# Feed-forward first layer: the inner dimension split 128 + 64 instead of 96 + 96, the short products of two tiles on two row groups of TensorE

## The chip, the cores and the metric

One core of a Trainium2 chip runs one program. The metric is the device time of one execution in microseconds, the median of several runs. TensorE multiplies a stationary operand (loaded by LDWEIGHTS) with a moving one and writes to PSUM, which has 8 banks of 512 fp32 columns on 128 partitions; VectorE (DVE), ScalarE (ACT) and GpSimd (POOL) do the rest, SyncE starts DMAs.

## The reference, cut to what matters

A small vision tower in fp32: eight images, 3136 tokens of 192 numbers each.

```python
h = _L0_tok_ref(x, ...)                       # convolution, tokens of D = 192
h = h + _L0_attn_ref(_layernorm(h), ...)      # attention over channels
h = h + _L0_ffn_ref(_layernorm(h), ...)       # this change is here
h = h + _L1_attn_ref(_layernorm(h), ...)      # linear attention, 12 heads
h = h + _L1_ffn_ref(_layernorm(h), ...)       # mixture of 16 experts

# inside _L0_ffn_ref, for all tokens but the first six of an image:
patch_out = gelu(patch_tokens @ fc1_w.T + fc1_b) @ fc2_w.T + fc2_b   # 192 -> 768 -> 192
```

The six class tokens of an image take another path (two of five small networks, chosen by a gate).

## The kernel before, in words

Names: D = 192, DH = 96, F = 768, FT = 6 (tiles of 128 of the 768 hidden numbers), T = 112 tokens to a chunk, four chunks to a **quad** (448 tokens), NQ = 7 quads to an image, 8 images, so 56 quads. The program is written by hand for each engine, in the order in which that engine works, with semaphores between them. There is no scheduler: an engine that waits holds up all that stands behind it in its own list.

An fp32 product appears in the trace as two MATMUL records of the same shape, called passes here, each with its own LDWEIGHTS. A transpose appears as one.

For each image the first half (`front`) runs: attention mixing (L462), then the feed-forward layer of the seven quads, then sums for the next layer (L792, L794). In the feed-forward part TensorE's list is, for quad i:

- `fc1_of(i)` (L671 to L683): for each of the six tiles f, two products that add up in PSUM bank 2 + f % 4: stationary 96 x 128 of the weights, moving 96 x 448 of `xT`, for each half of the 192 inputs. So 12 products, 24 passes (L681). Tile 4 writes the bank of tile 0 again and waits until ScalarE has read that (`gelu_done`), tile 5 that of tile 1. Ahead of tile 2 stands a hook `freed()`: for some quads it waits or does other work there.
- `turn_next(i)` (L685): the 8 transposes of the next quad's normalized tokens `xh` into banks 0 and 1 (L454), for which `turn` (L448) waits on `xh_ready` and `xt_ready`.
- in some quads work of the class tokens (L629, L640, L648, L655, L667) and `fill`, small products for the expert routing of the image before (L476).
- `fc2_of(i)` (L689): waits for all six gelus, then 24 products, 48 passes of 192 columns (L701).

The hooks: for quad 0 `results_added` (transposes L571 for the routing of the image before; then, behind fc1, `last_logits`, L579, which waits for the third gelu); for quad 1 `ordered` (waits for `prio`, DVE's L1752, which reads banks 4 and 5); for quad 2 `hidden_read` (waits for `pre`, DVE's L1867, which reads banks 4 and 5); for quad 6 `second_half_read` (with one more `fill`). Quads 0 and 1 of the first image have no work of an image before.

ScalarE's list for quad i: `gelus(i)` (L1230, six gelus of 128 x 448 from PSUM into `hid`, L1237), then `turned_next(i)` (L1240): `xt_out` copies the transposed tokens from banks 0 and 1 to `xT`, one copy of 96 x 448 for each pair of chunks (L1114), then four copies for the routing (L1129). In quad 2 the gelus stand behind two functions for the class tokens, whose tables have to be loaded (L1266, L1268).

`xT` is shared: all other stages read it as two halves of 96 rows. The weights lie in one packed array, loaded by DMA at the start.

Which part of the 128 x 128 array a product uses follows from its shapes in this program: 32 stationary rows take one of four row groups by the partitions at which they lie (`scores`, L907: 32 x 112 stationary operands at partitions 0, 32, 64, 96, each to its own bank), up to 32 stationary columns one of four column groups (L957, L918, L640), anything over 64 the whole array. The names of the arrays are those of the program; `W` stands for all packed weights, `U` for a large shared buffer (hid is in it).

Of the kernel before, what the change touches and what calls it, by code (L numbers as in the profile page):

```python
# [19 lines left out]
ACT = mybir.ActivationFunctionType  # L20
# [5 lines left out]
D = 192  # L26
DH = D // 2
OUTW = IMG // 2
T = 2 * OUTW
L = OUTW * OUTW  # L30
NC = L // T
NQ = NC // 4
# [3 lines left out]
F = 768  # L36
FT = F // 128
# [8 lines left out]
TPASS = 4  # L46
# [20 lines left out]
def pack_plan():  # L67
# [4 lines left out]
        ("temp", DH, 2), ("offblock", DH, DH),  # L72
        ("fc1", DH, 2 * F), ("fc1_b", 128, FT), ("fc2", 128, FT * D), ("fc2_b", T, D),
        ("wqkv", DH, 2 * 3 * D), ("wug", DH, 2 * (D + 2 * HL)), ("wo", DH, 2 * D),
# [33 lines left out]
def build_tower(nc, xin, packed, out, rows, wi, wo_e, nb=B):  # L108
    where, total = pack_columns()
    ctx = ExitStack()  # L110
    with ctx:
        def sb(name, shape, dt=F32):
            return ctx.enter_context(nc.sbuf_tensor(name, shape, dt))
# [5 lines left out]
        PS = ctx.enter_context(nc.psum_tensor("PS", [128, 8, 512], F32))  # L119
# [8 lines left out]
        def spread(ap, axis, n):  # L128
# [7 lines left out]
        halves = {n: w(n).rearrange("p (k n) -> p k n", k=2)  # L136
                  for n in ("wq0", "wk0", "wvT", "wproj", "fc1", "wqkv", "wug", "wo", "router", "atom_in")}
        fc2 = w("fc2").rearrange("p (k n) -> p k n", k=FT)
        ident, tri, ones, zeros = w("ident"), w("tri"), w("ones"), w("zeros")
# [29 lines left out]
        xh = sb("xh", [T, 4, D])  # L169
        xT = sb("xT", [DH, 2, 4, T])  # L170
        bns = sb("bns", [T, 4, 6])
# [270 lines left out]
        def _(pe):  # L442
            mm, tr = nc.tensor.matmul, nc.tensor.transpose
# [152 lines left out]
            def front(b, after=None):  # L596
# [61 lines left out]
                def class_out(half):  # L658
# [10 lines left out]
                    pE.mark(m, "out" if half else "out0")  # L669

                def fc1_of(i, freed=lambda: None):  # L671
                    q = b * (TPASS * NQ) + NQ + i
                    g = b * NQ + i
                    pe.wait_ge(S["xt_ready"], 2 * q + 4)
                    for f in range(FT):
                        if f == 2:
                            freed()
                        if f >= 4:
                            pe.wait_ge(S["gelu_done"], FT * g + f - 3)
                        for k in range(2):  # L680
                            m = mm(PS[:, 2 + f % 4, 0:4 * T], halves["fc1"][:, k, f * 128:(f + 1) * 128],  # L681
                                   xT[:, k, :, :].rearrange("p c t -> p (c t)"), start=k == 0, stop=k == 1)
                        m.then_inc(S["fc1_done"], 1)  # L683

                def turn_next(i):  # L685
                    for p in range(2):
                        turn(b * (TPASS * NQ) + NQ + i + 1, p)

# [410 lines left out]
        def _(act):  # L1099
            A = nc.scalar.activation  # L1100
# [10 lines left out]
            def pair_out(q, p, bk):  # L1111
# [3 lines left out]
                  ACT.Copy).then_inc(S["xt_ready"], 1)  # L1115

            def xt_out(q):

                for p in range(2):
                    pair_out(q, p, p)  # L1120
# [63 lines left out]
            def front(b, after=None):  # L1184
# [40 lines left out]
                deviations(1, aR2, slice(0, 4), "sd0")  # L1225
                xt_out(b * (TPASS * NQ) + NQ)
                act.wait_ge(dC.sem, dC.value(b * NQ + NQ - 1, "keep"))
# [12 lines left out]
                def turned_next(i):  # L1240
                    xt_out(b * (TPASS * NQ) + NQ + i + 1)
                    left(i)
# [1204 lines left out]


def _ktiles(m, size):

    k, n = m.shape
    return np.transpose(m.reshape(k // size, size, n), (1, 0, 2)).reshape(size, -1)


def _packed(a):
# [16 lines left out]
    def lanes(v, n=T):  # L2472
# [16 lines left out]
        "offblock": np.where(heads[:, None] == heads[None, :], 0.0, NEG).astype(np.float32),  # L2489
        "fc1": _ktiles(a["L0_ffn_fc1_w"].T, DH), "fc1_b": a["L0_ffn_fc1_b"].reshape(FT, 128).T,  # L2490
        "fc2": _ktiles(a["L0_ffn_fc2_w"].T, 128), "fc2_b": lanes(a["L0_ffn_fc2_b"]),
# [49 lines left out]
```

## Time and profile before

| | |
|---|---|
| time, median of 3 runs | 5043.79 us (5042.15 to 5044.0) |
| the profiled execution's own time | 5033.31 us |
| its span, first to last instruction | 5031.5 us |
| mean granted TensorE clock over the span | 0.95 |
| TensorE busy / DVE / ScalarE / GpSimd | 90% / 57% / 38% / 31% |
| L681 (first layer), busy | 520.5 us, 1344 passes |
| L701 (second layer), busy | 451.0 us, 2688 passes |

Stretches of the trace are given in us from the span's start. The feed-forward part of the fifth image lies at 3002 to 3145 us. In a timeline row the second number is the time from the first record's start to the last one's end, and a pass's record lasts longer than the time to the next pass, since passes overlap in the pipeline: the next one starts after 0.376 us where a record of 448 columns lasts 0.54 us.

### The profile page before, as it was taken

What the parts mean: (1) busy time and instruction counts of PE and PEld (TensorE: products, weight loads), DVE (VectorE), ACT (ScalarE), POOL (GpSimd) and SP (SyncE); (2) the same over time, 40 slices, a digit from 0 to 9 for tenths busy, and PEclk for the clock granted to TensorE, in tenths of its full rate; (3) what the DMA queues carried; (4) which work ended last, traced back from release to release, by engine and by line L of the source; (5) the groups of instructions that cost most, each with busy time, mean ns of one, the idle gap of its engine ahead of it and who ended that gap; (6) DMA issues with size and microseconds to landing.
All of it is one profiled execution on the core that took longest, in us unless ns stands there. A gap on an engine that the chain in (4) does not pass through costs nothing.

```text
span 5031.5 us, 144203 instructions
## 1 busy us (share of the span) xinstructions
PE 4535.7 (90%) x54006; PEld 3742.5 (74%) x54006; DVE 2866.6 (57%) x8045; ACT 1917.2 (38%) x4338; POOL 1547.7 (31%) x2206
## 2 busy tenths in 40 slices
PE   6989989899989989899998989899998989887698
PEld 6778877787777877788777877788777877676476
DVE  3445665565655665566656665566655665566432
ACT  1333453344424443344433453344433444354111
POOL 0123332233213322333223331233222332243344
PEclk8989999999999999999999999999998999998799
DMA  4001001010110001010110002000011001000233
GB/s 152 22 10 30 18 27 47 25 28 6 52 30 25 23 16 58 20 29 10 44 38 25 23 1 69 23 25 14 29 44 30 28 1 60 23 2 4 88 103 84
DMA packets 124744, 174.43 MB, mean 35 GB/s; under 512 B 6565, under 2 KB 116258, under 8 KB 122018
## 3 DMA queue, kind: packets, MB, share of 16 engines
q1 hardware_dynamic: 117794, 155.18, 10.2%
q0 software_dynamic: 6528, 13.51, 0.9%
q8 instruction: 278, 4.55, 0.4%
q14 instruction: 144, 1.18, 0.1%
HBM read 123.45 MB, written 45.23 MB: 34 GB/s over the span
## 4 chain that ended last, share of the span: by engine, by line
PE 60%; issue 22%; POOL 7%; DVE 7%; ACT 3%; DMA 1%; POOLq 0%; DVEq 0%; ACTq 0%; SPq 0%
PE PS L681 9%; PE PS L701 8%; PE PS L462 6%; PE PS L486 5%; PE PS L1073 3%; PE PS L957 3%; PE PS L907 3%; PE PS L939 3%; PE PS L1083 2%; PE PS L454 2%; POOL U L2344 2%; POOL qk L2305 2%; PE PS L842 2%; POOL U L2348 2%; PE PS L792 1%
## 5 line engine op out<-in xcount | busy, mean ns | idle before, releaser
L681 PE MATMUL PS<-xT,W 96*128 96x448 f32 x1344 | 520.5, 541 | 11.2 <-ACT U L1237 5.8
L2063 DVE TENSOR_TENSOR U<-PS,cq 112x384 f32<-112x384 f32 x448 | 184.0, 452 | 519.6 <-PE PS L957 518.9
L486 PE MATMUL PS<-W,xs 128*112 128x192 f32 x2240 | 435.5, 347 | 47.4 <-issue 20.8
L701 PE MATMUL PS<-W,U 128*112 128x192 f32 x2688 | 451.0, 327 | 0.7 <-ACT U L1237 0.7
L701 PEld LDWEIGHTS PS<-W,U 128*112 128x112 f32 x2688 | 433.6, 177 | 3.5 <-ACT U L1237 1.8
L2052 DVE TENSOR_TENSOR U<-PS,W 112x336 f32<-112x336 f32 x896 | 392.6, 499 | 76.4 <-PE PS L907 67.2
L486 PEld LDWEIGHTS PS<-W,xs 128*112 128x112 f32 x2240 | 381.6, 188 | 69.1 <-issue 29.9
L681 PEld LDWEIGHTS PS<-xT,W 96*128 96x128 f32 x1344 | 251.1, 190 | 242.6 <-issue 219.6
L1237 ACT ACTIVATE U<-PS,W 128x448 f32<-128x448 f32 x336 | 208.4, 634 | 497.2 <-PE PS L681 497.0
L462 PE MATMUL PS<-W,xT 96*112 96x216 f32 (+1 forms) x1792 | 368.0, 351 | 21.4 <-ACT xT L1382 21.4
L2305 POOL TENSOR_TENSOR qk<-U 112x384 f32<-112x384 f32 x224 | 223.0, 995 | 457.9 <-DVE U L2029 457.4
L831 PE MATMUL PS<-W,xT 96*112 96x384 f32 x896 | 345.7, 510 | 14.4 <-issue 7.4
L1114 ACT ACTIVATE xT<-PS 96x448 f32<-96x448 f32 x448 | 229.5, 537 | 326.6 <-PE PS L454 324.7
L2266 POOL TENSOR_TENSOR U<-h,W 112x384 f32<-112x384 f32 x112 | 114.4, 1024 | 753.3 <-DVE U L1603 608.8
L462 PEld LDWEIGHTS PS<-W,xT 96*112 96x112 f32 x1792 | 302.6, 182 | 46.2 <-ACT xT L1382 34.1
L2260 POOL TENSOR_TENSOR hc<-hc,W 112x768 f32 x112 | 205.3, 1833 | 423.4 <-ACT xh L1195 326.4
L2344 POOL TENSOR_TENSOR U<-U 112x192 f32<-112x192 f32 x224 | 128.3, 593 | 666.8 <-DVE hc L2067 525.1
L1367 ACT ACTIVATE state<-PS 32x144 f32<-32x144 f32 x864 | 241.7, 280 | 182.5 <-PE PS L918 175.1
L907 PE MATMUL PS<-U 32*112 32x112 f32 x5376 | 252.7, 280 | 33.1 <-issue 16.8
L957 PE MATMUL PS<-U 112*32 112x48 f32 (+1 forms) x21504 | 279.0, 208 | 2.8 <-issue 2.8
L939 PE MATMUL PS<-state,U 128*112 128x192 f32 x1344 | 269.6, 338 | 9.3 <-DVE U L2063 8.8
L957 PEld LDWEIGHTS PS<-U 112*32 112x32 f32 (+1 forms) x21504 | 247.6, 107 | 40.0 <-issue 19.7
(296 smaller groups left out, 9003.3 us busy)
## 6 DMA issues: line engine op xcount, KB each, us to landing
xs<-xin SPq DMA_DIRECT2D x112, 560.0 KB, 4.2
U<-packed SPq DMA_DIRECT2D x16, 1440.0 KB, 7.9
rows<-h SPq DMA_DIRECT2D x56, 343.0 KB
out<-U SPq DMA_DIRECT2D x56, 336.0 KB, 2.9
W<-wi SPq DMA_DIRECT2D x16, 576.0 KB, 4.9
hc<-wo_e SPq DMA_DIRECT2D x16, 576.0 KB, 5.8
W<-packed SPq DMA_DIRECT2D x1, 5472.0 KB, 15.7
W<-packed SPq DMA_DIRECT2D x1, 3840.0 KB, 13.8
```

The costliest lines, as they stand in the source:

```text
L462: m = mm(PS[0:T, bk, j * n:(j + 1) * n], x[:, k, 2 * p + j, :], weight[:, k, at:at + n], start=k == 0, stop=k == 1)
L486: m = mm(o, xs[:, p, plane, (2 * j + row) * OUTW:(2 * j + row + 2) * OUTW], conv_w[:, tap, :], start=tap == 0, stop=tap == TAPS - 1, skip_ ...
L681: m = mm(PS[:, 2 + f % 4, 0:4 * T], halves["fc1"][:, k, f * 128:(f + 1) * 128], xT[:, k, :, :].rearrange("p c t -> p (c t)"), start=k == 0 ...
L701: m = mm(PS[0:T, 6 + p, j * D:(j + 1) * D], hid[:, k, 2 * p + j, :], fc2[:, k, :], start=k == 0, stop=k == FT - 1)
L831: m = mm(bank(2 + c, T, 2 * D), xT[:, k, c, :], halves["wqkv"][:, k, 0:2 * D], start=k == 0, stop=k == 1)
L907: m = mm(PS[0:T, 2 + j, k * T:(k + 1) * T], kT[lanes, k, :], qT[lanes, c % 3, k, :], start=True, stop=True)
L939: mm(PS[0:T, k // 2, (k % 2) * 12 * HD:(k % 2 + 1) * 12 * HD], qT[:, c % 3, k, :], state[:, c % 2, k, :, :].rearrange("p j d -> p (j d)"), ...
L957: m = mm(PS[at:to, n // 8, (n % 8) * 3 * HD:(n % 8 + 1) * 3 * HD], att[:, c % 2, k, j, at:to], v3[:, c, n, :, :].rearrange("p j d -> p (j ...
L1114: A(xT[:, :, 2 * p:2 * p + 2, :], bank(bk, DH, 4 * T).rearrange("p (k c t) -> p k c t", k=2, c=2), ACT.Copy).then_inc(S["xt_ready"], 1)
L1367: m = A(state[lanes, (c + 1) % 2, :, j, :], PS[lanes, 7, 0:9 * HD].rearrange("p (k d) -> p k d", k=3), ACT.Copy)
L2052: tt(att[:, c % 2, :, j, :], bank(2 + j, T, 3 * T).rearrange("p (k t) -> p k t", k=3), spread(tri, 1, 3), ALU.mult).then_inc(S["s_out"], 1)
L2305: tt(qk[:, c, :, 0:HD], rope1[:, c, :, :], rope2[:, c, :, :], ALU.add).then_inc(S["qk_ready"], 1)
```

## The change

The 192 inputs are split into 128 and 64. `xT` becomes a view of `xT_rows`, 128 partitions high. For the feed-forward layer plane 0 of `xT_rows` holds inputs 0 to 127, plane 1 holds inputs 128 to 191 twice, on partitions 0 to 63 and on 64 to 127. The weights `fc1` are packed to match: 128 rows of 768 columns for the long products, then 384 columns in which the 64 short rows of the even tiles lie on the lower partitions, and those of the odd tiles on the upper ones (1152 columns instead of 1536). `fc1_of` does the long products of tiles 0 to 3, then their four short ones, then the long and the short products of tiles 4 and 5. `turn_next` turns 128 and 64 columns instead of 96 and 96, and `rows_out` on ScalarE takes the place of `xt_out` for these quads: three copies to a pair of chunks (128 x 224, and 64 x 224 twice) instead of one of 96 x 448. All other stages keep their halves of 96.

```diff
-        ("fc1", DH, 2 * F), ("fc1_b", 128, FT), ("fc2", 128, FT * D), ("fc2_b", T, D),
+        ("fc1", 128, F + F // 2), ("fc1_b", 128, FT), ("fc2", 128, FT * D), ("fc2_b", T, D),
...
-        xT = sb("xT", [DH, 2, 4, T])
+        xT_rows = sb("xT", [128, 2, 4, T])
+        xT = xT_rows[0:DH]
...
+                fc1 = w("fc1")
+
                 def fc1_of(i, freed=lambda: None):
                     q = b * (TPASS * NQ) + NQ + i
                     g = b * NQ + i
                     pe.wait_ge(S["xt_ready"], 2 * q + 4)
-                    for f in range(FT):
-                        if f == 2:
-                            freed()
-                        if f >= 4:
-                            pe.wait_ge(S["gelu_done"], FT * g + f - 3)
-                        for k in range(2):
-                            m = mm(PS[:, 2 + f % 4, 0:4 * T], halves["fc1"][:, k, f * 128:(f + 1) * 128],
-                                   xT[:, k, :, :].rearrange("p c t -> p (c t)"), start=k == 0, stop=k == 1)
-                        m.then_inc(S["fc1_done"], 1)
+                    for some in (range(0, 4), range(4, FT)):
+                        for f in some:
+                            if f == 2:
+                                freed()
+                            if f >= 4:
+                                pe.wait_ge(S["gelu_done"], FT * g + f - 3)
+                            mm(PS[:, 2 + f % 4, 0:4 * T], fc1[:, f * 128:(f + 1) * 128],
+                               xT_rows[:, 0, :, :].rearrange("p c t -> p (c t)"), start=True, stop=False,
+                               skip_group_check=True)
+                        for f in some:
+                            lanes = slice((f % 2) * 64, (f % 2) * 64 + 64)
+                            mm(PS[:, 2 + f % 4, 0:4 * T], fc1[lanes, F + f // 2 * 128:F + (f // 2 + 1) * 128],
+                               xT_rows[lanes, 1, :, :].rearrange("p c t -> p (c t)"), start=False, stop=True,
+                               skip_group_check=True).then_inc(S["fc1_done"], 1)
 
                 def turn_next(i):
+                    q = b * (TPASS * NQ) + NQ + i + 1
                     for p in range(2):
-                        turn(b * (TPASS * NQ) + NQ + i + 1, p)
+                        pe.wait_ge(S["xt_ready"], 2 * q + p + 1)
+                        pe.wait_ge(S["xh_ready"], 2 * q + p + 1)
+                        for j in range(2):
+                            tr(PS[:, p, j * T:(j + 1) * T], xh[:, 2 * p + j, 0:128], ident[0:T, 0:T])
+                            t = tr(PS[0:D - 128, p, (2 + j) * T:(3 + j) * T], xh[:, 2 * p + j, 128:D],
+                                   ident[0:T, 0:T])
+                        t.then_inc(S["turned"], 1)
...
+            def rows_out(q):
+                for p in range(2):
+                    act.wait_ge(S["turned"], 2 * q + p + 3)
+                    A(xT_rows[:, 0, 2 * p:2 * p + 2, :], bank(p, 128, 2 * T).rearrange("p (c t) -> p c t", c=2), ACT.Copy)
+                    for low in (0, D - 128):
+                        m = A(xT_rows[low:low + D - 128, 1, 2 * p:2 * p + 2, :],
+                              PS[0:D - 128, p, 2 * T:4 * T].rearrange("p (c t) -> p c t", c=2), ACT.Copy)
+                    m.then_inc(S["xt_ready"], 1)
...
-                xt_out(b * (TPASS * NQ) + NQ)
+                rows_out(b * (TPASS * NQ) + NQ)
...
-                    xt_out(b * (TPASS * NQ) + NQ + i + 1)
+                    rows_out(b * (TPASS * NQ) + NQ + i + 1)
```

## Rows read from the trace of the kernel before

**Rows 1.** The page: busy time by engine, and the chain that ended last.

```profile
PE 4535.7 (90%) x54006; PEld 3742.5 (74%) x54006; DVE 2866.6 (57%) x8045; ACT 1917.2 (38%) x4338; POOL 1547.7 (31%) x2206
...
PE 60%; issue 22%; POOL 7%; DVE 7%; ACT 3%; DMA 1%; POOLq 0%; DVEq 0%; ACTq 0%; SPq 0%
```

**Rows 2.** Busy time in the feed-forward part of the fifth image (then PEclk, DMA).

```profile
2994.00:3146.00 152.00, 148.84 (x793) 110.39 (x792) 85.33 (x262) 61.63 (x112) 29.43 (x24) 1.00 0.20 60
```

**Rows 3.** Chain through one quad: start, us, what.

```profile
3067.01 9.02 PE PS L681 x24
3076.03 0.77 PE PS L454 x8
...
3079.20 7.88 PE PS L701 x48
```

**Rows 4.** Timeline of scores (row groups) and the transposes behind them.

```profile
991.57 1.17 PE L907 MATMUL PS<-U 32*112 32x112 f32 x24
992.68 0.51 PE L842 MATMUL PS<-W,qk 112*128 112x112 f32 x3
```

**Rows 5.** One line's instructions: duration in ns, min/median/max.

```profile
L907 PE MATMUL PS<-U x5376: 251/257/525, 371.0 to 4608.6; 32*112 32x112 f32 x200
```

**Rows 6.** Timeline where whole-array products follow the row groups.

```profile
957.73 1.29 PE L907 MATMUL PS<-U 32*112 32x112 f32 x24
958.94 1.88 PE L486 MATMUL PS<-W,xs 128*112 128x192 f32 x10
```

**Rows 7.** Timeline of four column groups with 512 moving columns.

```profile
3033.86 3.63 PE L640 MATMUL PS<-W,xcT 96*32 96x512 f32 x32 [0.27 <-ACT xcT L1256]
```

**Rows 8.** Timeline where a transpose of 12 columns follows whole-array products.

```profile
2631.26 1.30 PE L486 MATMUL PS<-W,xs 128*112 128x192 f32 x7
...
2632.39 0.26 PE L806 MATMUL PS<-W,smax 112*12 112x112 f32 x1
```

**Rows 9.** Timeline of an ordinary quad: passes, and gelus behind them.

```profile
3066.84 9.19 PE L681 MATMUL PS<-xT,W 96*128 96x448 f32 x24
...
3068.55 0.63 ACT L1237 ACTIVATE U<-PS,W 128x448 f32<-128x448 f32 x1 [7.99 <-PE PS L681]
```

**Rows 10.** ScalarE groups, shapes kept apart: busy, mean ns.

```profile
L1367 ACT ACTIVATE state<-PS 32x144 f32<-32x144 f32 x864 | 241.7, 280 | 182.5 <-PE PS L918 175.1
L1114 ACT ACTIVATE xT<-PS 96x448 f32<-96x448 f32 x448 | 229.5, 537 | 326.6 <-PE PS L454 324.7
```

**Rows 11.** Timeline of quad 0: the copies ahead of the first layer.

```profile
3000.33 0.93 PE L454 MATMUL PS<-W,xh 112*96 112x112 f32 x8
3000.92 0.97 ACT L1114 ACTIVATE xT<-PS 96x448 f32<-96x448 f32 x2 [3.71 <-PE PS L454]
...
3001.94 2.52 PE L681 MATMUL PS<-xT,W 96*128 96x448 f32 x6 [0.68 <-ACT xT L1114]
```

**Rows 12.** Timeline of quad 1: the routing sums that `ordered` waits for.

```profile
3023.45 9.19 PE L681 MATMUL PS<-xT,W 96*128 96x448 f32 x24
...
3025.43 0.62 DVE L1752 TENSOR_TENSOR U<-U,PS 112x448 f32<-112x448 f32 x1
```

**Rows 13.** Timeline of quad 2: `pre`, the table load and the late gelus.

```profile
3047.03 6.20 PE L681 MATMUL PS<-xT,W 96*128 96x448 f32 x16
...
3049.28 0.18 DVE L1867 TENSOR_TENSOR U<-PS,W 128x36 f32<-128x36 f32 x1
...
3051.79 1.28 ACT L1237 ACT_TABLE_LOAD   x1
...
3053.08 2.21 ACT L1237 ACTIVATE U<-PS,W 128x448 f32<-128x448 f32 x4
3053.77 3.27 PE L681 MATMUL PS<-xT,W 96*128 96x448 f32 x8 [0.54 <-ACT U L1237]
```

**Rows 14.** Timeline of quad 6: the last gelu, the second layer.

```profile
3135.61 0.63 ACT L1237 ACTIVATE U<-PS,W 128x448 f32<-128x448 f32 x1 [0.87 <-PE PS L681]
...
3136.29 0.42 PE L701 MATMUL PS<-W,U 128*112 128x192 f32 x1
```

More of the change, by code:

```diff
@@ L136, in build_tower @@
         halves = {n: w(n).rearrange("p (k n) -> p k n", k=2)
-                  for n in ("wq0", "wk0", "wvT", "wproj", "fc1", "wqkv", "wug", "wo", "router", "atom_in")}
+                  for n in ("wq0", "wk0", "wvT", "wproj", "wqkv", "wug", "wo", "router", "atom_in")}
         fc2 = w("fc2").rearrange("p (k n) -> p k n", k=FT)
@@ L2446, in _planes, with _long_and_short @@
     return planes.reshape(n, 2 * CIN, PLANES, (OUTW + 1) * OUTW)
+def _long_and_short(m):
+    short = m[128:].reshape(D - 128, FT // 2, 2, 128).transpose(2, 0, 1, 3).reshape(128, F // 2)
+    return np.concatenate([m[:128], short], axis=1)
 def _ktiles(m, size):
@@ L2489, in _packed @@
         "offblock": np.where(heads[:, None] == heads[None, :], 0.0, NEG).astype(np.float32),
-        "fc1": _ktiles(a["L0_ffn_fc1_w"].T, DH), "fc1_b": a["L0_ffn_fc1_b"].reshape(FT, 128).T,
+        "fc1": _long_and_short(a["L0_ffn_fc1_w"].T), "fc1_b": a["L0_ffn_fc1_b"].reshape(FT, 128).T,
         "fc2": _ktiles(a["L0_ffn_fc2_w"].T, 128), "fc2_b": lanes(a["L0_ffn_fc2_b"]),
```

## The prediction, made before the changed kernel ran

> **What bounds the kernel now.** I read the page first: TensorE is busy for 90% of the span, no other engine for more than 57%, and TensorE holds 60% of the chain that ended last [rows 1]. Then the busy times of the stage that is changed: in the feed-forward part of one image TensorE is busy for 148.8 of 152 us, ScalarE for 62, DVE for 85, and the granted clock is 1.00 [rows 2]. So here TensorE's own passes set the pace, at 2.4 GHz. The chain shows one quad as it repeats: 9.02 us of first layer, 0.77 us of transposes, 7.88 us of second layer, with nothing between [rows 3]. A pass of 448 columns thus takes 9.02 / 24 = 0.376 us, or 0.84 ns a column; the transposes give 0.096 us for 112 columns. What the change can gain is passes; what it can lose is whatever makes TensorE wait between them.
>
> **Passes.** Before, a quad has 24 of 448 columns. After, 12 long ones and 12 short ones; if the short ones of two tiles run side by side they fill 6 places, 18 in all. That removes 6 x 0.376 = 2.26 us from a quad. I take the long pass at the same 0.376 us: what streams is 448 columns, whatever the rows.
>
> Do two row groups run side by side? The trace has four of 32 rows, none of 64. Twelve score products, 24 passes of 112 columns, span 1.17 us to the last record's end [rows 4]; a record lasts 0.257 us at its median [rows 5], so the last pass starts 0.91 us after the first. One after the other the 24 passes would put it at 23 x 0.095 = 2.2 us. So they overlap, and they do so although the two passes of one product use the same rows. The nearest row with a length like ours is the class tokens' 32 passes over column groups, most of them of 512 columns: 3.63 us [rows 7], where one at a time takes over 12 us. I count pairs as fully side by side, with 0.02 to 0.03 us a quad for the second group's late start and for a wait below.
>
> **Changing the shape of the array.** The score passes end with a record that starts at 957.73 + 1.29 - 0.26 = 958.76; the whole-array pass behind it starts at 958.94, 0.18 us later where a pass takes 0.095: a drain of 0.09 us [rows 5, 6]. The ten passes that follow then take 1.88 us with a last record of 0.33, so nine steps take 1.55 where 9 x 0.163 (192 columns at 7.88 / 48 = 0.164) is 1.47: 0.09 us more, for the first weights, which couldn't be loaded ahead. For 128 columns of weights I take 0.20 us for a change in all. Ahead of a transpose it is cheaper: 992.68 against 991.57 + 0.91 + 0.095 is 0.10 us, and two steps take 0.51 - 0.26 = 0.25 for 0.19: 0.16 us together, 0.15 taken [rows 4]. A quad has three changes inside fc1 (long to short, back, long to short) and one on leaving: 3 x 0.20 + 0.15 = 0.75 us. Bounds: 0.09 each if the first weights slip in under the drain, 0.25 each if loading for two groups comes one after the other, so 0.36 to 1.00. The Trainium skill, "TensorEngine Tiling (Array Packing)", Key Properties, says that changing the tiling mode drains TensorE; the trace agrees, and gives the price that the page lacks.
>
> **Transposes.** Eight before and after, 112 moving columns each. Half of them now have 64 stationary columns. If that put them on a narrower array, the shape would change eight times in a quad. The nearest row: a transpose with 12 columns starts 0.16 us after the last whole-array pass begins (2631.26 + 1.30 - 0.33 = 2632.23, then 2632.39) [rows 8], the step of any 192-column pass, so without a drain. Seven of the eight such transposes stand behind a busy array and all show it. I take 0; the other end is a rival.
>
> **An ordinary quad** then gains 2.26 - 0.75 - 0.03 = 1.48 us. Two checks of what becomes late:
> - Tile 0 is now finished only with its short product. With t = 0 at the first pass, long ones end at 3.01, the change takes 0.20, tile 0 ends at 3.96. A gelu starts 0.21 us after the last pass of its tile has streamed (3066.84 + 4 x 0.376 = 3068.34, gelu at 3068.55) and takes 0.63 [rows 9]: done at 4.80. TensorE is free for tile 4 at 4.71 plus the drain. It fits, with the 0.03 above.
> - Gelus 4 and 5 both come after the last pair, 0.53 us apart (four take 2.21 us) [rows 13], so the last one ends 0.21 + 0.53 + 0.63 = 1.37 us after fc1. The change and the transposes cover 0.15 + 0.77 of it, and the 0.45 left is covered by the fill (about 0.8 us, L476) or the class work that stands in every ordinary quad but quad 4 of the first image. In quad 6 there are no transposes, below.
>
> ScalarE's copies: a copy of 144 columns takes 0.28 us, one of 448 0.54 [rows 10], so 0.35 for 224, and about 0.24 from start to start (448 columns do it in 0.43). Six instead of two a quad: some 0.6 us more, hidden under the 7.88 us of second layer, on an engine that is 40% busy here. Only ahead of quad 0 does TensorE wait for them.
>
> **Quads that are not ordinary**, for the seven later images:
> - Quad 0: before, the first copy starts at 3000.92 and TensorE at 3001.94 [rows 11]. After, six copies take 5 x 0.24 + 0.35 = 1.55: TensorE starts at 2.5, 0.56 us later. Leaving towards L579 costs 0.20. Net gain 2.26 - 0.80 - 0.03 - 0.56 = 0.87. The third gelu, which L579 waits for, ends at about the time fc1 does.
> - Quad 1: `ordered` stands ahead of tile 2. `prio` is done at 3026.05, 2.60 us into fc1 [rows 12]; tile 2 was reached after 8 passes, 3.01 us, and is now reached after 4, 1.50 us. TensorE waits 1.17 us with the semaphore. All that is queued behind goes late with it. Net gain 0.26, with 0.05 for the class tokens' copy behind the last gelu.
> - Quad 2: `pre` comes at 2.43 and holds tile 2 too, but what decides is ScalarE: its first gelu starts at 3053.08, behind a table load, and tile 4 at 3053.77, 6.74 us into fc1 [rows 13]. Neither hangs on TensorE's speed here. From there 4 long passes and a pair follow, 2.5 us with the changes, instead of 8 passes, 3.1. Net gain 0.50.
> - Quad 6: fc2 starts 0.06 us after the last gelu ends (3135.61 + 0.63 = 3136.24, then 3136.29) [rows 14]. With two gelus behind the last pair it starts 1.43 after fc1's end instead of 0.90. Net 2.26 - 0.60 - 0.03 - 0.52 = 1.11.
> - Quads 3 to 5: 3 x 1.48 = 4.44.
>
> Sum: 7.2 us an image. The first image has no work of an image before: quad 0 gains some 0.1 (its gelus are held by a table load), quad 1 the full 1.48, quad 4 loses 0.45, the rest as above: 7.1. Together 7 x 7.2 + 7.1 = 58 us. The packed weights are 3.5% shorter, worth half a microsecond at the start. Forecast: 58.5 us off. The profiled execution took 5033.3, so it would take 4975; the median of the runs stands 10.5 us above it, and 5043.8 - 58.5 = 4985.
>
> **Rivals.**
> - *Program order.* If a pass never started before the one ahead of it in the list, the second group would wait for the first's second pass: four short products would take 5 places, two would take 3, 8 instead of 6. That gives back 2 x 0.376 x 56 = 42 us: 5027. For it: nothing in the rows; against: 0.91 us for the scores, where this order would need at least 11 x 0.095 + 0.095 = 1.14 [rows 4, 5], and 3.63 us where it would need over 6 [rows 7]. The Trainium skill, "TensorE: Matmul & The Clock Gate", Part 3 (What overlaps and what doesn't), states just this order, that matmuls start and end as they stand in the program; these rows don't agree. Chance 0.10.
> - *The 64-column transposes change the shape.* Eight changes a quad, 1.1 us (four into the narrow shape at 0.12, four out of it at 0.15 to 0.20), 63 us: 5048, no change that can be told. Against it the seven transposes of 12 columns [rows 8]; for it, 64 is another size. Chance 0.09.
> - *Slower: no overlap at 64 rows.* Twelve short passes one after the other give back the 2.26 us of each quad, 126 us: 5112. It decides once less than 54% of the short passes' time is hidden, since 126 - 58 = 68 us of changes and waits are paid either way. Against it rows 4 and 7, though neither has 64 rows that add to a bank already written. Chance 0.06.
> - Other waits, 5003 to 5023: 0.05. The forecast as it stands: 0.70.
>
> **Range and chances.** The forecast's own range is 4970 to 5003: changes at 0.10 or 0.25 us each instead of the prices above move it by 20 down or 14 up, waits that hide each other by some more. Reaching on to 5035 takes in program order and leaves out the last two rivals and the tails, under 2 in 10. A measurement of this kernel tells some 0.2% (10 us) from no change. Faster: 0.70 + 0.10 + 0.05, less tails: 0.83. Same: 0.08. Slower: 0.09.
>
> **What would show it.** In the profile after: L681's place taken by 12 passes of 128 rows and 12 of 64 in a quad, whose 64-row passes start in twos; one quad's first layer 7.5 us instead of 9.02 in the chain; gaps of 0.2 us at three places in it; transposes still 0.77 to 0.8 us; a wait of 1.2 us in quad 1 on L1752, 1.0 in quad 2 on L1867, and 0.5 in quad 6 on the gelu. I am wrong if the 64-row passes start one by one, if the transposes take 1.9 us, or if fc2 waits for gelus in ordinary quads.

## The result, and the profile after

Five runs of the changed kernel on one chip took 4991.05 us at the median (4977.49 to 5006.01), five of the kernel before on the same chip 5044.0 (5042.15 to 5046.12): ratio 0.9907, 95% interval 0.9886 to 0.9928, so 0.9% faster, 53 us. Forecast were 4985 and a range of 4970 to 5035. The profiled execution of the changed kernel took 4977.49 us, with a span of 4975.6 us and a mean granted clock of 0.951; before it was 5033.31, 5031.5 and 0.95.

The page after: busy time by engine, the shares by engine of the chain that ended last, and the group of the long products.

```profile
PE 4454.7 (90%) x54006; PEld 3659.1 (74%) x54006; DVE 2876.9 (58%) x8045; ACT 1953.6 (39%) x4562; POOL 1549.4 (31%) x2206
...
PE 59%; issue 22%; POOL 7%; DVE 7%; ACT 3%; DMA 1%; POOLq 0%; DVEq 0%; ACTq 0%; SPq 0%
...
L684 PE MATMUL PS<-xT,W 128*128 128x448 f32 x672 | 290.0, 561 | 36.1 <-ACT xT L1137 12.9
```

The same group on the page before:

```profile
L681 PE MATMUL PS<-xT,W 96*128 96x448 f32 x1344 | 520.5, 541 | 11.2 <-ACT U L1237 5.8
```

The profile by line, where the 64-row passes and the new copies stand:

```profile
L689 PE MATMUL PS<-xT,W 64*128 64x448 f32 x672 | 156.6, 571 | 0.0
...
L1137 ACT ACTIVATE xT<-PS 64x224 f32<-64x224 f32 x224 | 77.2, 345 | 1.3
...
L1135 ACT ACTIVATE xT<-PS 128x224 f32<-128x224 f32 x112 | 40.1, 358 | 29.8 <-PE PS L700 28.0
```

As many passes as before ([rows 1], x54006 in both), and TensorE is busy 81 us less. Of these, 74 lie in the first layer: 672 long passes for 290.0 us and 672 short ones for 156.6 make 447 us, where 1344 equal ones took 520.5. TensorE's idle time ahead of passes of the first layer has grown from 11.2 to 36.1 us. 81 us less of work and 25 more of idle time make the 56 us between the two spans. New numbers of the lines: long products L684, short ones L689, transposes L699 (128 columns) and L700 (64), second layer L716, gelus L1261, copies L1135 (128 rows) and L1137 (64 rows).

The chain through one ordinary quad, to be held against [rows 3]:

```profile
3023.91 3.01 PE PS L684 x8
3026.92 1.70 PE PS L689 x8
3028.62 1.74 PE PS L684 x4
3030.36 0.95 PE PS L689 x4
3031.31 0.24 PE PS L699
3031.55 0.10 PE PS L700
```

Eight long passes still take 8 x 0.376 = 3.01 us. Eight short ones take 1.70, which is four times 0.376 and 0.19 for the change of shape; four short ones take 0.95, two times 0.376 and 0.20. The four long ones between them take 1.74, 0.24 more than their steps: the change again, and 0.04 us of waiting for the first gelu.

The chain counts from end to end of records. The timeline gives the starts of the layer's first pass and of the first transpose behind it:

```profile
3023.75 3.17 PE L684 MATMUL PS<-xT,W 128*128 128x448 f32 x8
...
3031.24 0.32 PE L699 MATMUL PS<-W,xh 112*128 112x112 f32 x1
```

That is 7.49 us where there were 9.02. The first transpose's record is 0.06 us longer than the others', and the next one starts 0.15 us behind it. All the following ones start 0.095 us apart, 128 and 64 columns in turn, so these two do not count as different shapes.

That the short passes run in twos is seen in the timeline (second number: first start to last end):

```profile
3027.70 0.19 PEld L689 LDWEIGHTS PS<-xT,W 64*128 64x128 f32 x2 [0.18 <-issue]
...
3028.08 0.54 PE L689 MATMUL PS<-xT,W 64*128 64x448 f32 x2
```

and in the durations of this line's single instructions (ns, minimum, median, maximum):

```profile
L689 PEld LDWEIGHTS PS<-xT,W x672: 182/186/187, 152.7 to 4226.1; 64*128 64x128 f32 x168
L689 PE MATMUL PS<-xT,W x672: 536/536/640, 152.7 to 4226.5; 64*128 64x448 f32 x168
```

Two passes of 536 ns each have started and ended within 0.54 us, and the two weight loads ahead of them, 186 ns each, within 0.19 us. They belong to two tiles. In the trace the second pass of each short product updates a semaphore and the first doesn't. Of the 672 short passes 336 start within 0.02 us of the one before, and each time the two are both first passes or both second ones. So the second pass of the first tile, which stands between the two first passes in program order, runs behind both. In e2 below, where both tiles use the same rows, no two of the 672 start less than 0.37 us apart.

The waits of TensorE (line waited at, releaser: us in total, times, longest):

```profile
PE PS L684 <- ACT xT L1137: 12.9, 8, 1.6
...
PE PS L684 <- ACT U L1261: 8.5, 9, 2.2
...
PE PS L684 <- DVE U L1776: 7.5, 7, 1.1
...
PE PS L684 <- DVE U L1891: 7.1, 8, 0.9
```

The second to fourth are those that the prediction named: the late gelus in quad 2, the routing sums in quad 1 and `pre` in quad 2. The first is longer than it said. It stands ahead of quad 0, as the timeline there shows, to be held against [rows 11]:

```profile
2958.80 0.36 ACT L1135 ACTIVATE xT<-PS 128x224 f32<-128x224 f32 x1 [3.70 <-PE PS L700]
...
2959.06 0.70 ACT L1137 ACTIVATE xT<-PS 64x224 f32<-64x224 f32 x2
...
2959.78 0.36 ACT L1135 ACTIVATE xT<-PS 128x224 f32<-128x224 f32 x1
...
2960.04 0.70 ACT L1137 ACTIVATE xT<-PS 64x224 f32<-64x224 f32 x2
...
2960.79 1.02 PE L684 MATMUL PS<-xT,W 128*128 128x448 f32 x2 [1.64 <-ACT xT L1137]
```

The two 64-row copies of a pair take 0.70 us, twice 0.35: one behind the other. Six copies keep TensorE waiting for 1.64 us instead of 0.68, so quad 0 starts 0.96 us later.

Quad by quad in the image whose rows were shown (the sixth by count, image 5 from 0; ahead of the prediction it is called the fifth), from the two traces:

| quad | first layer before, us | after | change of the gaps around it | gain | predicted |
|---|---|---|---|---|---|
| 0 | 9.91 | 8.46 | start 0.96 later, exit 0.07 | 0.42 | 0.87 |
| 1 | 9.02 | 8.81 | exit 0.06 | 0.15 | 0.26 |
| 2 | 9.85 | 9.39 | exit 0.06 | 0.40 | 0.50 |
| 3 to 5 | 3 x 9.02 | 3 x 7.49 | exit 3 x 0.05 | 4.44 | 4.44 |
| 6 | 9.92 | 8.39 | wait for the gelu 0.42 | 1.11 | 1.11 |
| sum | | | | 6.52 | 7.2 |

Seven such images and 5.8 us in the first, counted from the transposes ahead of its first layer, make 51.5 us. What the shorter weights are worth at the start can't be told: in the two traces of the changed kernel the first layer starts at 149.5 and at 154.1 us.

Runs of one kernel differ by more than most of these terms, and mostly with their mean granted clock. I fitted a line through the 86 runs whose clock is on record (all but the five of the kernel before beside the first result): a constant for each kernel and one slope, by which 0.001 of mean clock is worth 4.0 us. It leaves a scatter of 3.2 us. At a clock of 0.950 it gives the kernel before 5032.5 +- 1.2 us and the changed one 4979.2 +- 2.0 (95%), a difference of 53.3 +- 2.3 us. I call this "at equal clock" below. It joins runs on several chips, and it takes out most of what a fall of the clock costs. The two spans lie 55.9 us apart, 3 us more than that: chance of the two executions.

### The profile page after: what moved, and what is told of

Same layout as the page of the kernel before. It is cut to its first block, busy times and chain, and to the rows that moved or that the text cites. A ratio compares the mean times of both kernels' runs of the same rounds, so it can differ in the third digit from the quotient of the medians.

```text
span 4975.6 us, 144427 instructions
## 1 busy us (share of the span) xinstructions
PE 4454.7 (90%) x54006; PEld 3659.1 (74%) x54006; DVE 2876.9 (58%) x8045; ACT 1953.6 (39%) x4562; POOL 1549.4 (31%) x2206
## 4 chain that ended last, share of the span: by engine, by line
PE 59%; issue 22%; POOL 7%; DVE 7%; ACT 3%; DMA 1%; POOLq 0%; DVEq 0%; ACTq 0%; SPq 0%
PE PS L716 8%; PE PS L463 6%; PE PS L684 5%; PE PS L487 5%; PE PS L1088 3%; PE PS L689 3%; PE PS L972 3%; PE PS L922 3%; PE PS L1098 3%; PE PS L954 2%; POOL U L2368 2%; POOL qk L2329 2%; PE PS L857 2%; POOL U L2372 2%; PE PS L807 2%
## 5 line engine op out<-in xcount | busy, mean ns | idle before, releaser
L716 PE MATMUL PS<-W,U 128*112 128x192 f32 x2688 | 451.0, 327 | 3.6 <-ACT U L1261 3.6
L716 PEld LDWEIGHTS PS<-W,U 128*112 128x112 f32 x2688 | 433.6, 177 | 7.1 <-ACT U L1261 5.5
L1261 ACT ACTIVATE U<-PS,W 128x448 f32<-128x448 f32 x336 | 188.6, 634 | 442.2 <-PE PS L689 442.1
L684 PE MATMUL PS<-xT,W 128*128 128x448 f32 x672 | 290.0, 561 | 36.1 <-ACT xT L1137 12.9
L1129 ACT ACTIVATE xT<-PS 96x448 f32<-96x448 f32 x336 | 175.6, 538 | 292.8 <-PE PS L455 291.3
L972 PEld LDWEIGHTS PS<-U 112*32 112x32 f32 (+1 forms) x21504 | 248.3, 107 | 41.2 <-issue 20.8
L2348 POOL TENSOR_TENSOR U<-U,ck 112x576 f32<-112x576 f32 x224 | 256.1, 1164 | 22.5 <-POOL cq L2353 17.9
```

The source lines that it names most:

```text
L684: mm(PS[:, 2 + f % 4, 0:4 * T], fc1[:, f * 128:(f + 1) * 128], xT_rows[:, 0, :, :].rearrange("p c t -> p (c t)"), start=True, stop=False, ...
L716: m = mm(PS[0:T, 6 + p, j * D:(j + 1) * D], hid[:, k, 2 * p + j, :], fc2[:, k, :], start=k == 0, stop=k == FT - 1)
L972: m = mm(PS[at:to, n // 8, (n % 8) * 3 * HD:(n % 8 + 1) * 3 * HD], att[:, c % 2, k, j, at:to], v3[:, c, n, :, :].rearrange("p j d -> p (j ...
L2348: tt(v3[:, c, :, :, :], spread(vs[:, c, :].rearrange("p (h d) -> p h d", h=HL), 2, 3), spread(ck[:, c, :, :], 3, HD), ALU.mult).then_inc(S ...
```

## The experiments

Ten runs follow: eight edited kernels, and two kernels a second time. All diffs are against the changed kernel; ratios are to the kernel before, run beside them on the same chip (e1, e2 and e6 on one chip, a0, e3, e4 and e5 on another, e7, e8 and a1 on a third). Each time is the median with the lowest and highest run.

**What the shape changes and the pairs are worth: e1_padded, e2_one_group.** In e1 the short products use the whole array: their weights are filled up with zeros to 128 rows, so that the other tile's lanes add nothing. In e2 all short products lie on the lower 64 rows, so that no two can run side by side, and only the shape changes.

```diff
-                            lanes = slice((f % 2) * 64, (f % 2) * 64 + 64)
-                            mm(PS[:, 2 + f % 4, 0:4 * T], fc1[lanes, F + f // 2 * 128:F + (f // 2 + 1) * 128],
+                            lanes = slice(0, 128)      # e2: slice(0, 64)
+                            mm(PS[:, 2 + f % 4, 0:4 * T], fc1[lanes, F + f * 128:F + (f + 1) * 128],
```

> Same split, order, copies and waits as the changed kernel, but the short products are done by the whole array: 128 rows, of which the 64 of the other tile have zero weights. So 24 passes a quad, no change of the array's shape, nothing side by side. My theory: the time of before plus the waits that the new order brings (a later start of quad 0 by about 1.05 us, 1.1 us on the routing sums in quad 1, 0.2 in quad 2), 2.3 us an image: 5044 + 17 = 5061, and transposes at 0.095 us each. Rival (the change's gain comes from the order or the copies, not from the overlap): clearly under 5044.

> As the changed kernel, but all short products lie on the lower 64 rows, so that no two can run side by side. 24 passes a quad and the same changes of shape. My theory: e1_padded's time plus three changes at 0.19 us and one at 0.15 in each of 56 quads, 0.72 x 56 = 40 us: 5101; against the changed kernel (4991) the overlap of two groups is worth 2.26 us a quad less what waits on other engines hid, 105 to 125 us. In the trace 64-row passes 0.376 us apart, never two within 10 ns. Rival (shape changes are hidden or cost under 0.1 us each): within 20 us of e1_padded.

Measured: e1 5069.88 us (5062.65 to 5078.44), ratio to before 1.006 [1.0039, 1.008], at equal clock 5055 +- 3.4. e2 5106.7 (5098.43 to 5122.81), ratio 1.0138 [1.0113, 1.0162], at equal clock 5096 +- 3.4. TensorE's timeline of a first layer, in e1:

```profile
3064.87 1.74 PE L684 MATMUL PS<-xT,W 128*128 128x448 f32 x4 [0.89 <-DVE U L1891]
3066.45 3.17 PE L689 MATMUL PS<-xT,W 128*128 128x448 f32 x8
3069.46 1.67 PE L684 MATMUL PS<-xT,W 128*128 128x448 f32 x4
3070.96 1.67 PE L689 MATMUL PS<-xT,W 128*128 128x448 f32 x4
3072.46 0.26 PE L699 MATMUL PS<-W,xh 112*128 112x112 f32 x1
```

and in e2:

```profile
3069.47 1.74 PE L684 MATMUL PS<-xT,W 128*128 128x448 f32 x4 [1.08 <-DVE U L1776]
3071.14 3.27 PE L689 MATMUL PS<-xT,W 64*128 64x448 f32 x8
3074.34 1.77 PE L684 MATMUL PS<-xT,W 128*128 128x448 f32 x4
3076.04 1.77 PE L689 MATMUL PS<-xT,W 64*128 64x448 f32 x4
3077.74 0.32 PE L699 MATMUL PS<-W,xh 112*128 112x112 f32 x1
```

From group to group e1 needs 3.01, 1.50 and 1.50 us, e2 3.20, 1.70 and 1.70, the same passes in the same order: 0.19 to 0.20 us for each change. The first transpose in e2 has a record of 0.32 instead of 0.26, and the next one starts 0.15 us behind it instead of 0.095: 0.06 us for the weights that couldn't be loaded ahead. An ordinary quad takes 9.02 us in e1 and 9.70 in e2. So the whole change splits, at equal clock, into three parts, each known to 4 or 5 us: order, copies and waits +23 us (before to e1), shape changes +40 (e1 to e2), pairs -116 (e2 to the changed kernel). For the first part 17 had been expected, and the traces show 19: in a later image quad 0 starts 0.96 us later (not 1.05), quad 1 takes 1.3 more and quad 2 0.3. The pairs' full 6 x 0.376 x 56 = 126 us aren't reached, mainly because in quad 2 the late gelus take back 0.7 of 2.2 us, and in quad 6 the late last gelu 0.5.

**Would shorter groups be better: e6_pairs.** Tiles 0 and 1, 2 and 3, 4 and 5.

```diff
-                    for some in (range(0, 4), range(4, FT)):
+                    for some in (range(0, 2), range(2, 4), range(4, FT)):
```

> Tiles in three groups of two instead of four and two: two more changes of shape a quad, 0.38 us, but tile 2 and its hook come 0.95 us later. My theory: 56 x 0.38 = 21 us more, less the wait on the routing sums in quad 1 (1.1 us in seven images, 7.5) and what quad 2 hides (its tile 4 waits for ScalarE anyway, 3): 10 us above the changed kernel, 5001. The 1.07 us wait on DVE's routing sums is gone from the trace. Rival (only side-by-side work counts, changes are free): 4983, 8 us below the changed kernel.

Measured: 5002.14 us (4984.49 to 5011.95), ratio 0.991 [0.9881, 0.9939]; at equal clock 4982.3 +- 3.5, 3 +- 4 us above the changed kernel, where 10 above was expected and 8 below by the rival. The chain of an ordinary quad, from its first long pass:

```profile
3058.83 1.50 PE PS L684 x4
3060.34 0.95 PE PS L689 x4
3061.29 1.70 PE PS L684 x4
3062.99 0.95 PE PS L689 x4
```

Two changes more and 7.86 us instead of 7.49. Quad 1 hardly waits for `prio` any more (8.02 instead of 8.81 us), which gives 0.8 back of the 1.7 us that the changes cost in an image; over seven images that is 6 us more, between theory and measurement. So neither arrangement is better in every quad, and e4 uses that.

**The changed kernel again: a0_again.** No edit.

> The changed kernel once more, beside the three below on one chip. My theory: within its own spread, 4977 to 5006, about 4990; spread larger than the kernel before's 4 us, because the 1.6 us wait ahead of quad 0 lets the granted clock fall to 1.2 GHz in quad 0's first layer in some images and not in others, 1.7 us each. Rival (chance of the chip that day): a spread like that of before.

Measured: 4984.11 us (4977.09 to 4992.8), before 5034.15 (5022.03 to 5056.97), ratio 0.9897 [0.9877, 0.9918]. The gain repeats. The changed kernel doesn't spread more than the one before: that had agreed within 4 us in the first set only, and spreads over 35 us here. So that part of my theory fell with this run. The falls of the clock in quad 0 are there again (last section), but they don't show in the spread.

**The wait ahead of quad 0: e3_long_first.** ScalarE makes both 128-row copies first, and the long products wait for these alone.

```diff
-                    pe.wait_ge(S["xt_ready"], 2 * q + 4)
+                    pe.wait_ge(S["long_in"], 2 * g + 2)
...
+                        pe.wait_ge(S["xt_ready"], 2 * q + 4)
                         for f in some:
...
-                    A(xT_rows[:, 0, 2 * p:2 * p + 2, :], bank(p, 128, 2 * T).rearrange("p (c t) -> p c t", c=2), ACT.Copy)
+                    A(xT_rows[:, 0, 2 * p:2 * p + 2, :], bank(p, 128, 2 * T).rearrange("p (c t) -> p c t", c=2), ACT.Copy)\
+                        .then_inc(S["long_in"], 1)
+                for p in range(2):
```

> ScalarE copies the two 128-row pieces first and signals them; the long products wait for these alone, the short ones for the four 64-row copies. My theory: quad 0 starts 1.2 us earlier in each image (9.5 us in all), TensorE's wait there falls from 1.6 to 0.5 us, and the clock stays at 2.4 GHz in quad 0's first layer in all images, 1.7 us for each that fell: 12 to 17 us below the changed kernel. Rival (the clock's falls have nothing to do with this wait): 9.5 us or less, and falls in quad 0 as often as before.

Measured: 4981.22 us (4965.85 to 4995.99), ratio 0.9885 [0.986, 0.991]. The median is only 2.9 us under a0's; the clock of these runs was lower, and at equal clock it is 4968.6 +- 2.8, 10.6 +- 3.5 us under the changed kernel. Timeline of quad 0, ScalarE:

```profile
2964.15 0.74 ACT L1136 ACTIVATE xT<-PS 128x224 f32<-128x224 f32 x2 [3.71 <-PE PS L701]
2964.79 1.43 ACT L1140 ACTIVATE xT<-PS 64x224 f32<-64x224 f32 x4
```

and TensorE:

```profile
2964.95 1.77 PE L684 MATMUL PS<-xT,W 128*128 128x448 f32 x4 [0.45 <-ACT xT L1136]
```

TensorE starts 0.80 us after the first copy instead of 1.98, and the four 64-row copies (1.43 us) are hidden under the long passes. TensorE's waits for these copies add up to 3.6 us instead of 12.9. These 9.3 us agree with the 10.6 within its uncertainty. The 12 to 17 us of my theory had the clock's falls in them, most of which the equal clock takes out. No trace of a kernel with this edit has a fall in quad 0, but this one has one in quad 2 of the first image. So the wait is shown, and a gain from the clock is not.

**The wait in quad 1: e4_two_four.** Groups of two and four tiles in quad 1 of the later images, so that `ordered` stands behind 4 long and 4 short passes.

```diff
-                    for some in (range(0, 4), range(4, FT)):
+                    for some in ((range(0, first), range(first, FT))):
...
-                fc1_of(1, ordered)
+                fc1_of(1, ordered, 2 if after is not None else 4)
```

> In quad 1 of the seven later images the tiles go in groups of two and four instead of four and two, with the same number of changes of shape; tile 2, whose hook waits for the routing sums, comes 0.95 us later. My theory: that wait (7.5 us over seven images) falls to under 1 us in all, and nothing else is late, since 5.9 us of class work lie ahead of the second layer: 7 us below the changed kernel. Rival (the wait moves on to the gelus, four of which now come after the last short product): no change.

Measured: 4986.39 us (4973.91 to 4987.09), ratio 0.9892 [0.9869, 0.9915]. The median is 2.3 us above a0's, again at a lower clock; at equal clock it is 4972.1 +- 3.0, 7.1 +- 3.6 us less than the changed kernel. The waits of the changed kernel list 7.5 us on L1776, those of this one have no such row; quad 1 takes 7.62 us instead of 8.81, of which 0.3 come back ahead of the second layer, where the class tokens' copies are waited for. That makes (1.19 - 0.3) x 7 = 6.2 us.

**Both repairs: e5_both, and again: a1_both_again.** The two edits above together.

> Both edits together. My theory: they add up, 19 to 24 us below the changed kernel, 4967 to 4972. Rival (one wait hides the other): no more than the better of the two.

> The version with both repairs once more, on the same chip as the two other kernels of this set. If the gain of 20 us over the changed kernel at equal granted clock belongs to the kernel, it comes again: 4960 us at a clock of .950, within 3 us, and no clock fall inside the first layer of a first quad of a later image. If it was the chip of that day, it does not: 4970 or more at that clock.

Measured: 4974.99 us (4935.81 to 4985.37), ratio 0.988 [0.9856, 0.9905], at equal clock 4959.6 +- 3.0; then 4965.17 (4954.94 to 4978.9), ratio 0.9859 [0.9835, 0.9882], 4958.4 +- 3.0. The first median is 9.1 us under a0's. At equal clock the two repairs add up (10.6 + 7.1 against 19.6 and 20.8), where the traces show 9.3 + 6.2. This is the fastest of the kernels that ran, but for e8, which can't be told from it.

**Is it the number of shape changes or the waits: e7_short_first.** In the group of tiles 4 and 5 the short products come first, so a quad has two changes fewer.

```diff
+                    for f in (4, 5):
+                        pe.wait_ge(S["gelu_done"], FT * g + f - 3)
+                        short(f, True)
+                    for f in (4, 5):
+                        long(f, False).then_inc(S["fc1_done"], 1)
```

> The changed kernel with one thing moved: in the group of tiles 4 and 5 the 64-row products come before the 128-row ones, so the stream of a quad has the shapes long, short, short, long instead of long, short, long, short: one change of shape fewer inside the layer, and none ahead of the next transposes, which are 128 rows high. Theory A (what a quad costs is the sum of the passes that can pair and of the waits): 0.23 us for the short-to-long change and 0.15 us for the exit into the transposes are saved in a quad, one such change of 0.19 us comes in another place, but the short products of tiles 4 and 5 now have to wait for the first two gelus where the long ones had been waiting almost nothing, and the order of the work leaves TensorE idle there; together about 0.27 us more a quad, so some 15 us slower than the changed kernel: 4994 us at a granted clock of .950, against 4979. Theory B (only the number of shape changes counts): two changes of 0.19 us fewer in each of 54 quads, 21 us faster than the changed kernel: 4958 at the same clock. A result between 4972 and 4984 would speak for neither.

Measured: 5015.0 us (5009.2 to 5027.76), ratio 0.9962 [0.9943, 0.998]; at equal clock 4997.3 +- 2.8, 18 us slower than the changed kernel. Timeline of an ordinary quad in e7 (L685 short, L679 long, L1269 gelu):

```profile
3052.24 3.28 PE L685 MATMUL PS<-xT,W 64*128 64x448 f32 x12
3053.29 2.21 ACT L1269 ACTIVATE U<-PS,W 128x448 f32<-128x448 f32 x4 [9.34 <-PE PS L685]
3055.45 1.77 PE L679 MATMUL PS<-xT,W 128*128 128x448 f32 x4
```

Twelve short passes in pairs need 0.19 + 6 x 0.376 = 2.45 us of steps; the long passes start 3.21 after the first. The second gelu ends at 3053.29 + 0.53 + 0.63 = 3054.45. Tile 5's short product can't start before that, half a microsecond after tile 4's, and 3054.45 + 2 x 0.376 + 0.19 is 3055.4, where the long passes start. So the two don't run as a pair: their four passes start at 3053.98, 3054.46, 3054.50 and 3054.98, and of the 672 short passes of this kernel 224 start with a partner, those of tiles 0 to 3. A pair is as late as its later member. The quad takes 7.92 us instead of 7.49, less 0.05 at the exit. In quad 6 the last gelu comes no later than before, so nothing is lost there. With 0.36 us in each of the other six quads of an image, 8 images make 17 us. With the long product first, tile 5's bank is free (3029.06, when the second gelu ends) before its long passes start (3029.44), and the short ones find both tiles ready. The run speaks against Theory B, but since it changes the waits too, the price of a change of shape rests on e1 and e2.

**The wait ahead of the second layer: e8_each_gelu.** Both repairs, and each product of the first sum of the second layer waits for its own gelu, instead of one wait for all six.

```diff
-                    pe.wait_ge(S["gelu_done"], FT * g + FT)
...
+                                if p == 0 and j == 0:
+                                    pe.wait_ge(S["gelu_done"], FT * g + k + 1)
```

> The version with both repairs (long products ahead of the 64-row copies, the second quad of an image in groups of two and four), and in addition the second layer no longer waits for all six gelus of a quad before its first sum: each product of the first sum waits for the gelu that it reads. Theory A: the wait ahead of the second layer that stands in the seventh quad of each image (0.42 to 0.5 us, eight times) and in the first image's first and fifth quads goes, and nothing else moves: about 5 us faster than the version with both repairs, 4955 us at a granted clock of .950 against 4960. Theory B: the wait comes back at the last product of the first sum, since the last gelu is what is late, and only the five products ahead of it can be hidden: their duration is as long as the wait or shorter than it, gain between 0 and 2 us.

Measured: 4970.88 us (4966.12 to 4978.53), ratio 0.9872 [0.9851, 0.9893]; at equal clock 4957.4 +- 3.1, 1 to 2 us under the version with both repairs, which the uncertainty covers. In the first image quads 0 and 4 gain 0.58 us each and quad 6 0.95, together 2.1. In quad 6 of the later images, where the rest was to come from, the second layer starts 0.40 us earlier and takes 0.40 longer (9.74 instead of 9.34). The chain says why:

```profile
3092.96 0.63 ACT U L1265
3093.59 1.74 ACT xg L1157 x4
...
3095.35 1.28 ACT L1249
...
3096.64 0.32 ACT rs L1249
...
3098.27 0.56 PE PS L455 x4
...
3098.84 0.56 PE PS L455 x4
3099.41 3.92 PE PS L718 x24
```

In quad 6 what ends last is ScalarE's list: last gelu, four instructions for `xg`, a table load of 1.28 us, `rs`, and then the transposes of the next stage (L455), which stand in the middle of the second layer. TensorE only arrives there earlier. So neither theory holds as written: the gain is of Theory B's size, but the last gelu was not late for the sixth product. Another wait behind it is what holds the quad.

## Why the prediction was right, point by point

- *What bounds it*: right. TensorE is busy for 90% before and after, and the chain of the ordinary quad consists of its passes alone.
- *Pairs*: right. Twos start together, an ordinary quad gains 1.48 us as worked out, and e2 puts the pairs at 116 us. The Trainium skill, "TensorE: Matmul & The Clock Gate", Part 3 (What overlaps and what doesn't), has matmuls start as they stand in the program. By that order I estimate a first layer of 7.49 + 2 x 0.376 = 8.2 us in an ordinary quad. The trace, with 7.49, does not agree for passes on different row groups.
- *Shape changes*: right. 0.19 to 0.20 us inside the layer and 0.15 on leaving, 40 us in all against 3 x 0.20 + 0.15 = 0.75 us in 56 quads, 42 us. The change behind the 32-row score passes priced one for 64 rows well.
- *Transposes*: right, 0.095 us apart whether 128 or 64 columns. That rival is out.
- *Quads 1, 2 and 6*: right in place. In quad 1 `prio` holds TensorE up, in quad 2 the late gelus, in quad 6 the second layer starts 0.42 us later behind the end of the first. The 1.11 us there came out as forecast, though the second layer's wait is not what ends the quad: e8 removed it and the quad ended no earlier. ScalarE's list and the second layer both start at the last gelu, so the forecast had the right moment and not the whole path. Quads 1 and 2 gained 0.1 us less than forecast, since a pass behind a wait costs something itself: in e1's rows above the four long passes behind the wait start 1.58 us ahead of the next group, where four steps are 1.50.
- *Quad 0*: the step that was mis-sized is "about 0.24 from start to start" for a copy. That holds for a copy behind a 128-row one (0.26), but what follows a 64-row copy starts 0.35 to 0.37 later: 1.98 us from the first copy to TensorE's start instead of 1.55. So 0.42 us was gained where 0.87 was forecast, 3.2 us in seven images. In the first image it is worse: the table load ahead of the gelus now has to wait for tile 0 and starts 1.0 us later, so quad 0 loses 1.0 us where 0.1 was to be gained. Some 4 us in all. e3 took most of that wait away, 9.3 us by the traces.
- *The sum*: 58.5 forecast; 51.5 by the quads of the traces, 53.3 +- 2.3 at equal clock, 53 between the medians. 7.2 us an image were 6.5. That the profiled execution took 4977.5 us where 4975 was forecast is partly luck: 51.5 from the quads, less 6.7 for the falls of the clock (next point), and 11 of other differences make its 55.9.
- *Not foreseen*: the clock fell in quad 0 of four of the later images, 1.68 us each, 6.7 us in the profiled execution. The other stages and the start of that execution were 11 us shorter than in the profiled one of before. In the median of runs the two can't be told apart.

## What to carry to other kernels

A product with a short inner dimension is worth moving to row groups when the passes that it saves by pairs (here 2.26 us a quad) are more than its changes of shape (0.19 us each, 0.75 a quad) and the waits that a new order brings; count the changes, the copies that put the data on both groups of rows, and who is waited for by the first products of each group. Put the operand that comes late into a pass that doesn't need its partner yet: a pair is as late as its later member. Afterwards look at the few quads whose list differs from the ordinary one, since there 20 us more were to be had at equal clock, against 53 of the change itself.

## What the runs showed of the hardware that was not expected

The clock can fall inside a first layer. Granted clock in quad 0 of three later images of the changed kernel (stretch, its length, busy us and count of TensorE, its loads, DVE, ScalarE, GpSimd; then the clock, the DMA share, GB/s):

```profile
1270.80:1281.00 10.20, 10.18 (x33) 4.66 (x33) 4.70 (x17) 5.05 (x9) 0.00 (x0) 0.83 0.00 1
1834.50:1843.00 8.50, 8.49 (x33) 3.89 (x33) 4.71 (x17) 5.05 (x9) 0.00 (x0) 1.00 0.00 1
2397.40:2407.60 10.20, 10.19 (x33) 4.63 (x33) 4.70 (x17) 5.05 (x9) 0.00 (x0) 0.83 0.00 1
```

A mean of 0.83 over 10.2 us means that a part of this stretch ran at 1.2 GHz and the rest at 2.4. In that part the long passes start 0.75 us apart instead of 0.376, and the layer takes 10.14 us instead of 8.46. Ahead of the layer TensorE had been idle for 1.6 us in each of the seven later images. Four fell, three did not, and in the second trace of the same kernel it was five, in other images. With e1, e2, e4, e6 and e7, which keep that wait, there are seven traces, 49 such quads and 18 falls (none of them in e2). In the four traces with the long copies first, with 0.45 us idle there, none of 28 quads fell, and in the kernel before, with 0.68, none of 7.

It also fell in quad 2 of the first image, in the middle of the layer, where TensorE waits for the late gelus. This is e3's trace there:

```profile
192.60:205.30 12.70, 9.57 (x28) 3.64 (x27) 6.22 (x28) 3.69 (x6) 1.80 (x1) 0.87 0.01 1
```

With an idle time there of 2.2 us or more (3.0 in e6) it fell in five of nine traces: e3, e6, e7, e8 and a1, three of which have the long copies first. In the one trace of the kernel before, with 2.1 us, and in those of e1 and e2, with under 1 us, it did not. So e3's edit removes one place where the clock falls, not the falls. They go together with the longer waits; that these are the cause is likely but not shown, since no run changed the idle time alone. What decides from one image or run to the next stays open, as does why the mean clock differs between runs of one kernel (before: 5021 to 5057 us over 30 runs).

The second finding: 64-row copies of ScalarE in a row didn't overlap at all (e3's four start 0.36 us apart for 0.345 us of work), while a 64-row copy behind a 128-row one started 0.26 us after it, before that one's 0.36 us were over. This case doesn't tell why; every second 64-row copy also writes other partitions than it reads.
